# First chunk's norm chain inside the second chunk's rotation, second chunk's norm chain inside the attention loop

**Profiler page.** The page is one execution under the profiler, slowest core; times in us unless marked ns, Lnnn a source line. Parts: engine busy times, 40 slices in busy tenths (PEclk is TensorE's granted clock), DMA queues, the critical chain, the costliest instruction groups (busy, mean ns, idle before and its releaser), DMA issues.

```text
span 195.8 us, 4166 instructions; the slowest of 8 cores (190.5 to 195.8 us)
## 1 busy us (share of the span) xinstructions
PE 170.7 (87%) x1618; PEld 110.0 (56%) x1618; DVE 125.2 (64%) x273; ACT 112.8 (58%) x302; POOL 22.5 (12%) x34
## 2 busy tenths in 40 slices
PE   7599989997796598999899888999788989988983
PEld 2267747765353243556697755866232457887561
DVE  1466589613789954599943426289996689662362
ACT  2213437699236255398935388766653499943540
POOL 6004691000000000002320000000000003220000
PEclk9958999999699979999999999999999999999999
DMA  5999920014213105300000000144305300000001
GB/s 99 263 336 326 328 100 3 5 42 159 99 54 107 54 0 137 80 3 0 3 0 5 0 2 0 54 152 145 108 27 134 84 0 5 3 2 3 0 0 54
DMA packets 7371, 14.57 MB, mean 74 GB/s; under 512 B 820, under 2 KB 5560, under 8 KB 6968
## 3 DMA queue, kind: packets, MB, share of 16 engines
q1 hardware_dynamic: 7352, 14.31, 23.9%
HBM read 7.09 MB, written 0.26 MB: 38 GB/s over the span
## 4 chain that ended last, share of the span: by engine, by line
PE 46%; DVE 26%; ACT 12%; DMA 8%; issue 6%; SPq 1%; POOL 1%; ACTq 0%; DVEq 0%
PE bank L504 13%; DVE both L1338 5%; PE bank L981 4%; PE bank L853 4%; DMA both<-both 4%; DMA first_s<-first 4%; DVE qk L1349 3%; DVE negb L1429 3%; ACT a_prob L1147 3%; PE bank L762 2%; ACT a_prob L1154 2%; PE bank L498 2%; PE bank L633 2%; PE bank L777 2%; PE bank L575 2%
## 5 line engine op out<-in xcount | busy, mean ns | idle before, releaser
L1338 DVE TENSOR_TENSOR both<-both,tab_s 128x1024 f32<-128x1024 f32 (+2 forms) x16 | 22.1, 1386 | 6.7 <-DMA both<-both 6.7
L490 POOL TENSOR_TENSOR a_prob<-a_prob,recb 128x512 f32<-128x512 f32 x8 | 8.3, 1042 | 135.3 <-DVE recb L1453 135.3
L1073 ACT ACTIVATE both<-bank,first_s 128x256 f32<-128x256 f32 (+2 forms) x32 | 16.4, 512 | 11.2 <-PE bank L504 6.4
L1147 ACT ACTIVATE a_prob<-bank,negb,inv_norm 128x128 f32<-128x128 f32 x40 | 17.9, 471 | 8.3 <-DVE negb L1426 7.1
L504 PE MATMUL bank<-hT,wb_s 128*128 128x256 f32 (+2 forms) x64 | 20.8, 441 | 0.8 <-DVE hT L1485 0.7
L498 PE MATMUL bank<-idle_s 128*128 128x512 bf16 (+1 forms) x60 | 18.7, 423 | 2.1 <-DVE idle_s L1494 1.2
L504 PEld LDWEIGHTS bank<-hT,wb_s 128*128 128x128 f32 x64 | 11.6, 198 | 6.3 <-issue 2.1
L981 PE MATMUL bank<-hT,w_g 128*128 128x256 f32 (+5 forms) x48 | 13.2, 401 | 2.1 <-DVE oT L1672 1.3
L1077 ACT ACTIVATE sq<-bank 128x256 f32<-128x256 f32 (+2 forms) x32 | 13.5, 422 | 0.0
L1349 DVE TENSOR_TENSOR qk<-both 128x512 f32<-128x512 f32 (+2 forms) x16 | 12.3, 768 | 0.0
L1154 ACT ACTIVATE a_prob<-bank,negb,inv_norm 128x128 f32<-128x128 f32 x32 | 12.3, 497 | 0.0
(11 more groups left out here) (181 smaller groups left out, 344.4 us busy)
## 6 DMA issues: line engine op xcount, KB each, us to landing
both<-both SPq DMA_DIRECT2D x16, 128.0 KB, 2.1
both<-both SPq DMA_DIRECT2D x12, 160.0 KB, 2.2
wb_s<-wb SPq DMA_DIRECT2D x2, 768.0 KB, 16.8
tab_s<-tabs SPq DMA_DIRECT2D x1, 1280.0 KB, 14.8
late_s<-late SPq DMA_DIRECT2D x1, 1152.0 KB, 20.7
fold_s<-fold SPq DMA_DIRECT2D x1, 1098.0 KB, 17.7
vS<-vB SPq DMA_DIRECT2D x4, 256.0 KB, 3.1
both<-both SPq DMA_DIRECT2D x4, 192.0 KB, 2.8
```

The lines of the kernel that those rows point to most:

```text
L1073: act.activation(both[:, jb % RAWS // 2, 0, jb % 2, 0:w], bank[:, i % RING, 0:w], ACT.Identity, scale=vec_s[:, g:g + 1]).then_inc(raw_rdy, 1)
L1147: ins = act.activation(prob[:, t % 2, 0, h, :], s_bank[t % 2][:, 0, h * P:(h + 1) * P], ACT.Exp, bias=negb[:, t % 2, 0, h:h + 1], scale=scale,
L1338: dve.tensor_tensor(z, z, tab_s[:, r:r + 2, s].unsqueeze(2).to_broadcast([P, 2, 2, w]), ALU.mult).then_inc(prod_rdy, 1)
```

**Old kernel.**

| what | value |
|---|---|
| time, median of 3 runs | 198.86 us (196.13 to 208.94) |
| the profiled execution, its own time | 197.61 us |
| its span on the slowest core (others) | 195.8 us (190.5 to 194.8) |
| TensorE matmul busy | 170.7 us (87%) |
| VectorE busy | 125.2 us (64%) |
| ScalarE busy | 112.8 us (58%) |
| GpSimd busy | 22.5 us (12%) |
| chain that ended last | TensorE 46%, VectorE 26%, ScalarE 12%, DMA 8% |
| mean granted clock, slowest core | 0.965 |

**Computes.**

```python
def _layer(x, wqkv, qs, ksc, wo, lg, lb, w1, b1, w2, b2):
    h = shift_token(x)
    q, k, v = jnp.split(h @ wqkv, 3, axis=-1)
    q, k, v = (to_heads(q), to_heads(k), to_heads(v))    # 8 heads of 64
    q = l2norm(q) * qs
    k = l2norm(k) * ksc
    q, k = rotary_xpos(q, k)
    o = local_attention(q, k, v)                         # windows of 64, softmax over own and last window
    x = x + o.reshape(b, n, INNER) @ wo
    h = shift_token(x)
    h = layernorm(h) * lg + lb
    a, g = jnp.split(h @ w1 + b1, 2, axis=-1)
    return x + (a * gelu(g)) @ w2 + b2
...
x = x + _L0_attn_ref(xn, ...) + _L0_ffn_ref(xn, ...)     # the first is a causal attention block with an MLP
```

**Change tried.** Chunk 0's inverse roots are refined one rotation step earlier, and its keys are scaled during chunk 1's rotation, ahead of the last two rotations. The keys of chunk 1 are scaled in the attention loop, after the maxima of tile 2; its copy on ScalarE stands after the exponentials of tile 0. A `scale` now treats two key products in one instruction, from two banks (chunk 0) or two halves of one bank (chunk 1), so there are 8 in the program where there were 16. On TensorE the value products, the sums of the first branch's layernorm, the scores of tile 1 and the biases (`group_biases`) are placed anew around them. The biases' product in layer 0 now follows the scores of tile 1 and chunk 1's `turn_norms`. The first branch's hidden products in the loop stand one tile later.

```diff
--- before.py
+++ after.py
@@ -362,8 +362,12 @@
 
             return (l * CHUNKS + c) * B_QK // 2 + k // 2
 
-        def side_n(l, c, k):
-            return (l * CHUNKS + c) * 4 + k
+        def side_n(l, c, two):
+            return (l * CHUNKS + c) * 2 + two
+
+        def side(c):
+
+            return bank[:, 6:8, :] if c == 0 else bank[:, 6, :].rearrange("p (e q) -> p e q", e=2)
 
         def on(l, t):
 
@@ -745,10 +749,11 @@
                     elif t == 0:
                         for i in range(USE0[f"wo{l}"] - RING, USE0[f"wo{l}"]):
                             taken(pe, i)
-                        pe.wait_ge(side_free, side_n(l, 0, 3) + 1)
+                        pe.wait_ge(side_free, side_n(l, 0, 1) + 1)
+                        pe.wait_ge(turned, rows_pair(l, 0, B_QK - 1) + 1)
+                    if t == CHUNK_TILES[1][0]:
+                        pe.wait_ge(side_free, side_n(l, 1, 1) + 1)
                         pe.wait_ge(turned, rows_pair(l, 1, B_QK - 1) + 1)
-                    if t == CHUNK_TILES[1][0]:
-                        pe.wait_ge(side_free, side_n(l, 1, 3) + 1)
                     dst = s_bank[t % 2]
                     for g in range(1 if t == 0 else 2):
                         pe.matmul(dst[:, g, :], identb, wmask[min(t, 2)], start=True, stop=False, skip_group_check=True)
@@ -769,8 +774,6 @@
                         pe.wait_ge(win_norm[g], n + 1)
                         if n:
                             pe.wait_ge(win_laid[g], n)
-                        if t == 0:
-                            pe.wait_ge(side_free, side_n(l, 1, 3) + 1)
                         if l == 0 and g:
                             pe.wait_ge(late_bias, 1)
                         for h in range(4):
@@ -803,27 +806,29 @@
                                                start=True, stop=True, skip_group_check=True)
                     mm.then_inc(win_heads, 1)
 
-                def window_attention(l):
+                def window_attention(l, spread_norms):
 
 
                     for t in range(TILES):
-                        if t == 1:
-                            pe.wait_ge(side_free, side_n(l, 1, 3) + 1)
                         if t in (1, 2):
                             if t == 2:
                                 pe.wait_ge(late_bias, l + 1)
                             keep_warm(WINDOW_WARM[t - 1], head_bank[t - 1])
+                        if t == 1:
+                            spread_norms(1, 0)
                         if 1 < t + 1 < TILES:
                             window_scores(l, t + 1)
-                            if l == 0:
-                                a_hidden(0, t - 1)
+                        if l == 0 and t >= 2:
+                            a_hidden(0, t - 2)
                         if t == TILES - 1 and l:
                             head_sum(l, 0, 0)
                         if t >= 2:
                             window_weigh(l, t - 2)
                         if t >= 1:
                             window_turn(l, t - 1)
-                        if l == 0 and t == TILES - 2:
+                        if t == 1:
+                            spread_norms(1, 1)
+                        if l == 0 and t == TILES - 1:
                             a_hidden(0, 3)
                     if l == 0:
                         pe.wait_ge(a_hidden_kept[0], 4)
@@ -898,18 +903,20 @@
 
                         pe.wait_ge(rsp_rdy, l * CHUNKS + c + 1)
                         for n in range(len(CHUNK_TILES[c])):
-                            mm = pe.transpose(bank[0:24, 6 + c, n * 64:(n + 1) * 64].bitcast(BF16), rsp[:, c, n, :], identb)
+                            mm = pe.transpose(bank[0:24, 6 - c, n * 64:(n + 1) * 64].bitcast(BF16), rsp[:, c, n, :], identb)
                         mm.then_inc(rt_full, 1)
 
-                    def spread_norms(c, k):
-
-                        n, s = side_n(l, c, k), bc(l, c, k)
+                    def spread_norms(c, two):
+
+                        s = bc(l, c, 2 * two)
                         o, w = s.start - from_place(c, 0).start, width(s)
                         pe.wait_ge(rt_rdy, l * CHUNKS + c + 1)
-                        if c or k >= 2:
-                            pe.wait_ge(side_free, n - 1)
-                        pe.matmul(bank[:, 4 + 2 * (k % 2), 0:w], seln[:, k * P:(k + 1) * P], rT[:, c, o:o + w], start=True,
-                                  stop=True).then_inc(side_full, 1)
+                        if c or two:
+                            pe.wait_ge(side_free, side_n(l, c, two))
+                        for e, k in enumerate((2 * two, 2 * two + 1)):
+                            mm = pe.matmul(side(c)[:, e, 0:w], seln[:, k * P:(k + 1) * P], rT[:, c, o:o + w], start=True,
+                                           stop=True, skip_group_check=True)
+                        mm.then_inc(side_full, 1)
 
                     def values(t):
                         product(values_use(l, t), [(hT[:, t * P:(t + 1) * P], wb_s[:, l, 1024:1536])])
@@ -930,50 +937,43 @@
                             query_key(l, 1, k)
                         if l and k == 0:
                             sum_squares(l, 0, 1)
-                        if k == 4:
+                        if k == 3:
                             turn_sums(l, 0)
                         if l == 0 and k < ROPE_TILES:
                             keep_warm(ROPE_WARM, bank[:, 5, 0:CH])
                     if l == 0:
                         group_out()
+                    else:
+                        pe.wait_ge(a_added, CHUNKS)
+                    values(0)
                     sum_squares(l, 1, 0)
                     sum_squares(l, 1, 1)
+                    keep_warm(VALUES_WARM[l], head_bank[1])
+                    turn_norms(0)
+                    if l == 0:
+                        for w in range(2):
+                            taken(pe, USE0["a_wo"] + w)
+                        for c in range(CHUNKS):
+                            product(USE0["a_ln"] + c, [(center_s[:, :], aT[:, gc(c)])])
+                    values(1)
+                    spread_norms(0, 0)
+                    values(2)
+                    if l == 0:
+                        for c in range(CHUNKS):
+                            taken(pe, USE0["a_ln"] + c)
+                            product(USE0["a_ln_mean"] + c, [(ones_s[:, :], oT[:, 1, gc(c)])])
+                    values(3)
+                    turn_sums(l, 1)
+                    spread_norms(0, 1)
+                    values(4)
                     if l:
-                        pe.wait_ge(a_added, CHUNKS)
-                    for t in range(TILES):
-                        if t == TILES - 1:
-                            keep_warm(VALUES_WARM[l] // 2, head_bank[1])
-                            spread_norms(0, t - 2)
-                            turn_norms(1)
-                        values(t)
-                        if t == 0:
-                            keep_warm(VALUES_WARM[l], head_bank[1])
-                            turn_sums(l, 1)
-                        if l == 0 and t == 0:
-                            for w in range(2):
-                                taken(pe, USE0["a_wo"] + w)
-                            for c in range(CHUNKS):
-                                product(USE0["a_ln"] + c, [(center_s[:, :], aT[:, gc(c)])])
-                        if t == 1:
-                            turn_norms(0)
-                        if t in (2, 3):
-                            spread_norms(0, t - 2)
-                        if l == 0 and t == 2:
-                            for c in range(CHUNKS):
-                                taken(pe, USE0["a_ln"] + c)
-                                product(USE0["a_ln_mean"] + c, [(ones_s[:, :], oT[:, 1, gc(c)])])
-                    spread_norms(0, 3)
-                    for k in range(2):
-                        spread_norms(1, k)
+                        keep_warm(SPREAD_WARM, turn_bank[0])
+                    window_scores(l, 0)
+                    window_scores(l, 1)
+                    turn_norms(1)
                     if l == 0:
                         group_biases()
-                    else:
-                        keep_warm(SPREAD_WARM, head_bank[1])
-                    window_scores(l, 0)
-                    for k in range(2, 4):
-                        spread_norms(1, k)
-                    window_scores(l, 1)
-                    window_attention(l)
+                    window_attention(l, spread_norms)
 
                     def mlp_hidden(c, f, part):
                         s, w = HID_T[f]
@@ -1128,7 +1128,7 @@
                 def copy_norms(l, c):
                     act.wait_ge(rt_full, l * CHUNKS + c + 1)
                     n = len(CHUNK_TILES[c])
-                    act.activation(rT[:, c, 0:n * P], bank[0:24, 6 + c, 0:n * 64].bitcast(BF16), ACT.Copy).then_inc(rt_rdy, 1)
```

(64 more changed lines are left out.)

**Forecast.** It took the stretch between rotation and attention loop to be on the path in both layers: minus 4.8 us at the scores, plus 2.4 for scaling, plus 2.0 for waits, minus 0.4; from 197.9 to 197.5 us, range 194.3 to 200.7.

**Effect.** New time over old: 1.031, so slower.

The changed kernel took 202.39 us (median of 6 runs, 201.59 to 203.36); the kernel before took 196.61 us (median of 6). The ratio is 1.031, with a 95% interval of 1.027 to 1.036: slower by 3.1%. The forecast was 197.5 us and no change.

What follows compares the result with a forecast made beforehand.

Steps and rivals of the forecast that it cites:

- The give-back in the loop: Attention loops, both layers: scaling moved there costs about 1.2 us a layer, waits for chunk 1's norms about 1 us.
- the queue: Attention loop: chunk 1's spreading, ahead of tile 2's scores, waits for the last norm steps; about 1 us a layer.
- VectorE's scaling in the loop: Attention loop: some 1.5 us of scaling on a busy VectorE costs about 1.2 us a layer, 2.4 in all.
- The lead at the scores: Between rotation and attention loop: first scores some 2.3 us earlier in layer 1, about 2.5 us in layer 0.
- Two readings of the kernel before: Ahead of the scores, four chunk 1 scalings of about 0.4 us go; layer 0's biases reach VectorE no earlier.
- The strongest way to slower: Mid-rotation: chunk 0's scaling waits, holding VectorE 1.5 us more a layer; about 202.5 us; slower by over 2% had 0.07.
- the main forecast: End of layer 1's rotation: chunk 0's scaling pushes the last rotation's end from 146.71 to about 149.2 us.

**Why the prediction was wrong.**

The prediction put the first scores 2.3 us earlier in layer 1 and 2.5 us in layer 0, let the loops give back 2.2 us each, and came to minus 0.4 us. Measured was plus 5.8 us. It also started from 197.9 us for the kernel before, which took 196.61.

- **The give-back in the loop: this is the step that failed.** It was forecast at about 1.2 us for VectorE's scaling and about 1 us for waits, a layer. From the maxima of tile 1 to those of tile 4 the loop grew by 6.9 us in layer 0 (10.8 to 17.7) and by 4.7 in layer 1 (10.1 to 14.8), medians of eight cores.
- **The main cause.** VectorE makes the last two norm steps of chunk 1, 0.17 us each, behind the 1.2 us maxima of tile 1; TensorE has their transposition next in its order and idles 1.85 us in each layer; the scores of tile 2, which need nothing of chunk 1, queue behind it; and on most cores the granted clock then falls to 0.50, so that these scores take 1.99 us and not 1.10. With those two steps moved ahead of the maxima and nothing else changed, the kernel took 195.74 us instead of 202.39, 0.994 of the kernel before. With the scores of tile 2 put ahead of the transposition and the steps left late it took 197.68, 1.008 of the kernel before.
- **The clock, apart from the order.** The prediction did name the queue (the spreading ahead of the scores of tile 2, waiting for the last norm steps) and priced it at 1 us. It had no term for the clock. With idle matmuls in the two new waits of each layer (the 1.85 us, and 1.20 to 1.67 us ahead of the spreading for chunk 1's second pair of keys) and the order unchanged, the loop from tile 1 to tile 4 shrank by 3.1 us in layer 0 (17.7 to 14.6) and 1.6 in layer 1 (14.8 to 13.2); with the norm steps early it shrank by 4.1 and 1.3 (to 13.6 and 13.5). So over both loops the clock alone gave back 4.7 us, where taking the first wait away gave back 5.4. Only in the gap from tile 1 to tile 2 do clock and order come out nearly equal, 2.2 and 1.8 us in layer 0 and 1.2 and 1.1 in layer 1: the idle matmuls also filled the second wait, which the early steps left in. The kernel with idle matmuls took 200.13 us all the same, 2.3 less, though its middle core gained 3.4 us: in the profiled execution two of eight cores lost their clock later, in the tail of layer 0, and theirs were the longest spans. The Trainium skill, page "TensorE: Matmul & The Clock Gate", section "What's actually happening", says that the default state is the throttled one and activity releases it. The trace agrees that the clock follows what TensorE does: on core 4 an idle of 1.85 us was followed by a clock of 0.50, and idle matmuls in its place kept it at 1.00, though three of eight cores kept it behind the same idle in layer 1.
- **What the loop gave back even without that wait.** With the norm steps early, the loops were still 2.8 and 3.4 us longer than in the kernel before, where 2.2 had been forecast for each. TensorE's wait for the bank that the first scaling reads (1.66 us) is in them, and some cores lost the clock behind it.
- **VectorE's scaling in the loop: at most its forecast.** With it cut to 32 columns the kernel took 200.42 us, 2.0 less for both layers together, where 2.4 had been forecast. Only 0.5 us a layer shows as VectorE's own time between two maxima, and the middle core gained 0.8 us; how the rest splits stays open.
- **The lead at the scores: right in layer 1, too small in layer 0.** The maxima of tile 0 start 2.5 us earlier in layer 1 (22.5 against 25.0 us from the first rotation multiply) and 4.8 us earlier in layer 0 (25.8 against 30.6). Part of the surplus fits clock that the old order lost and the prediction did not count: in the kernel before the mean granted clock from 60 to 79 us lay between 0.77 and 0.96 by core, and the two cores with 0.94 and 0.96 began these maxima at 29.6 and 29.8 us, the others at 30.4 to 32.7. The product for the biases (1.05 us), which stood ahead of the first scores in layer 0 and now stands behind those of tile 1, fits as another part; no run separates the two.
- **Two readings of the kernel before.** The prediction removed all four scalings of chunk 1 ahead of the first scores. Two stood there, in one group with chunk 0's last (three scalings, 1.36 us), and two, 0.76 us together, behind the maxima of tile 0. And the biases were said to reach VectorE no earlier; they came 4.5 us earlier, 30.9 against 35.4 us from the first rotation multiply. Neither explains the miss.
- **The tail of layer 0: not in the sum.** The hidden products of the first branch moved one tile later, and the fourth one's copy left the bank that the head sums write only behind the last division. This stage grew from 9.4 to 11.3 us. With the fourth hidden product put between the two halves of tile 3's transposition, and its copy ahead of that division, it was 9.7 on all eight cores, and the kernel took 200.87 us, 1.5 less but not clear of the noise.
- **The strongest way to slower** was told as VectorE held up 1.5 us more in each layer by chunk 0's spread norms, while the loop returns everything: 202.5 us. The time came out close to it by a different way. VectorE did wait for these norms, 0.71 and 1.34 us in layer 0 and 0.52 and 0.55 in layer 1, but the rotation ended only 3.0 and 2.3 us later, near the 2.5 of the main forecast, and the first scores were early all the same. That the loop returns everything did come, by the wait and the clock above, for which that rival had no cause.

These prices do not simply add: where one wait goes, the next one (the bank of the second pair of keys, 1.66 us once the norm steps are early) takes a part.

**What to carry to other kernels.**

When a dependency chain is split and moved into a loop, follow it on every engine in program order: what stands behind its hand-over on the receiving engine waits too, whether or not it needs it. Put the short last steps of a chain ahead of the long instruction beside them when another engine waits for them; here 0.34 us ahead of 1.2 us was worth 6.65 us. Price a new idle of TensorE like this one with the time that the next work takes at half clock, on the core that has the worst of it, and look for the same cost in waits that a change removes.

**What the runs showed of the hardware.**

An idle of 1.85 us on TensorE was followed by a granted clock of 0.50 (1.2 of 2.4 GHz) on core 4 in both layers: 32 score matmuls took 1.99 us instead of 1.10 and two mask products 1.03 instead of 0.61. Not every core lost it equally, with the same program and the same idle in the same execution: in layer 0 all eight took 1.99 us for tile 2's scores, in layer 1 three took 1.10 and five 1.67 to 1.99. From the maxima of tile 2 to those of tile 3 in layer 1 three cores took 5.1 us and five 6.6 or 6.7. A wait that most cores passed at full clock (1.07 us in the tail of layer 0) had two of eight cores at 0.50 afterwards in the run with idle matmuls, and those two had the longest spans, 196.6 and 198.5 us against 195.8 and less. So the same idle cost different cores different amounts, and the kernel's time is that of the slowest core.
